# Attention and quantised feed-forward on one core: where the weights' turns stand in TensorE's step, and how the masks are built

## What was changed

The weights' stages move two steps earlier. The three turns of weights, of which one stood at the end of an even step and two in the odd step after it, now all stand in the odd step: behind the scores, behind the first half of the weighing, and behind the turned scores. The turn of the hidden tile stands ahead of the second half of the weighing. On ScalarE the copy of the values moves from ahead of the exponentials to the end of the step. Two of the three small operations on the block scales of the weights move from VectorE to GpSimd. GpSimd builds half of two masks at once and the other half after the first layer norm's factors; the third mask is a scaled copy by ScalarE. TensorE waits for the masks ahead of its first scores, no longer ahead of its first turn.

```diff
-W_LOAD = 4
-W_MAXIMA = 6
-W_FACTORS = 6
-W_NORM = 6
-W_POWERS = 7
-W_ROUND = 7
-W_BACK2 = 8
-W_CLAMP = 8
-W_TURN0 = 8
-W_TURN1 = 9
-W_TURN2 = 9
+W_LOAD = 2
+W_MAXIMA = 4
+W_FACTORS = 4
+W_NORM = 4
+W_POWERS = 5
+W_ROUND = 5
+W_BACK2 = 6
+W_CLAMP = 6
+W_TURN0 = 7
+W_TURN1 = 7
+W_TURN2 = 7
...
-CONSTS = 20
+CONSTS = 15
...
         @block.tensor
             pe.wait_ge(identb_ready, 3)
-            pe.wait_ge(consts_ready, CONSTS)
-            pe.wait_ge(picks_ready, 1)
...
             def scores(n):
                 u = n % 2
+                if n == 0:
+                    pe.wait_ge(consts_ready, CONSTS)
+                    pe.wait_ge(picks_ready, 2)
...
-            steps([(SCORE, scores), at(W_TURN1, turn_weights, 1), (TURN_Q, turn_q), at(WEIGH, weigh, 0),
-                   at(W_TURN2, turn_weights, 2), (TURN_K, turn_k), (SCORE, turned_scores),
-                   (SCORE, turn_maxima), (SCORE, mask_turned), (SCORE, subtract_maxima),
-                   at(WEIGH, weigh, 1), at(W_TURN0, turn_weights, 0), (TURN_H, turn_hidden)])
+            steps([(SCORE, scores), at(W_TURN0, turn_weights, 0), (TURN_Q, turn_q), at(WEIGH, weigh, 0),
+                   at(W_TURN1, turn_weights, 1), (TURN_K, turn_k), (SCORE, turned_scores),
+                   at(W_TURN2, turn_weights, 2), (SCORE, turn_maxima), (SCORE, mask_turned),
+                   (SCORE, subtract_maxima), (TURN_H, turn_hidden), at(WEIGH, weigh, 1)])
...
         @block.scalar
+            def scale_mask(n):
+                if n > 0:
+                    return
+                act.wait_ge(consts_ready, CONSTS)
+                nc.scalar.activation(masked_t, future_t, ACT.Copy, scale=MASKED / 100 / -ABSORB
+                                     ).then_inc(picks_ready, 1)
...
-            steps([(HIDDEN, hidden), at(W_TURN1, copy_weights, 1), (TURN_Q, copy_q),
-                   (NORMALISE, normalise), at(W_TURN2, copy_weights, 2), (TURN_K, copy_k),
-                   (WIDEN_H, widen), (COPY_VALS, copy_values), (SCORE, copy_maxima), (SCORE, exponentials),
-                   at(W_TURN0, copy_weights, 0), (TURN_H, copy_hidden)])
+            steps([(HIDDEN, hidden), at(W_TURN0, copy_weights, 0), (TURN_Q, copy_q),
+                   (NORMALISE, normalise), at(W_TURN1, copy_weights, 1), (TURN_K, copy_k),
+                   (WIDEN_H, widen), (TURN_K, scale_mask), (SCORE, copy_maxima), at(W_TURN2, copy_weights, 2),
+                   (SCORE, exponentials), (TURN_H, copy_hidden), (COPY_VALS, copy_values)])
...
         @block.gpsimd
-            def build_masks(n):
+            def build_masks(r):
+                rows = slice(r * HD, (r + 1) * HD)
...
+            def more_masks(n):
                 if n > 0:
                     return
-                pool.wait_ge(consts_ready, 8)
                 pool.wait_ge(shift_ready, 1)
...
+                build_masks(2)
+                build_masks(3)
                 pool.wait_ge(consts_ready, CONSTS)
+
+            pool.wait_ge(consts_ready, 7)
+            build_masks(0)
+            build_masks(1)
+            pool.wait_ge(consts_ready, 11)
...
+            def weight_factors(n):
+                if n % 2:
+                    return
+                i = n // 2
+                wait(pool, wy_ready, i * KINDS)
+                pool.wait_ge(ws_steps, i * 4 + 2)
+                nc.gpsimd.tensor_scalar(winv[:, :], wpow[:, :], -1.0, INV_BITS, ALU.mult, ALU.add
+                                        ).then_inc(ws_steps, 1)
+                wait(pool, wq_ready, i - 1)
+                nc.gpsimd.tensor_scalar(wfac[:, i % 2, :], wpow[:, :].bitcast(F32), 16.0, None, ALU.mult
+                                        ).then_inc(ws_steps, 1)
...
             steps([(OUT, add_attention), at(W_BACK2, round_weights_back, 2), (ROUND_H, round_hidden),
+                   (W_FACTORS, weight_factors),
                    at(W_NORM, normalise_weights, 0), at(W_NORM, normalise_weights, 1),
...
-                   at(W_ROUND, round_weights_back, 1), (INV_ROOT, inverse_root), (MASKS, build_masks)])
+                   at(W_ROUND, round_weights_back, 1), (INV_ROOT, inverse_root), (MASKS, more_masks)])
```

More of the change, by code:

```diff
@@ L558, in _ @@
             nc.gpsimd.memset(future_t[:, :, :], 0.0).then_inc(consts_ready, 1)
-            nc.gpsimd.memset(masked_t[:, :, :], 0.0).then_inc(consts_ready, 1)
             nc.gpsimd.memset(limit[:, :], -MASKED).then_inc(consts_ready, 1)
-            pool.wait_ge(consts_ready, 7)
+            pool.wait_ge(consts_ready, 6)
             nc.gpsimd.affine_select(out=limit[:, :], in_=limit[:, :], compare_op=ALU.is_ge,
@@ L564, in _ @@
                                     ).then_inc(consts_ready, 1)
-            def build_masks(n):
+            def build_masks(r):
+                rows = slice(r * HD, (r + 1) * HD)
+                nc.gpsimd.affine_select(out=future_s[rows, :, :], in_=future_s[rows, :, :],
+                                        compare_op=ALU.is_ge, fill=-ABSORB, base=0,
+                                        pattern=[[-HD, HG], [1, P]], channel_multiplier=-1
+                                        ).then_inc(consts_ready, 1)
+                nc.gpsimd.affine_select(out=future_t[rows, :, :], in_=future_t[rows, :, :],
+                                        compare_op=ALU.is_ge, fill=-ABSORB, base=0,
+                                        pattern=[[HD, HG], [-1, P]], channel_multiplier=1
+                                        ).then_inc(consts_ready, 1)
+            def more_masks(n):
                 if n > 0:
                     return
-                pool.wait_ge(consts_ready, 8)
                 pool.wait_ge(shift_ready, 1)
[L571 to L581, removed]
+                build_masks(2)
+                build_masks(3)
                 pool.wait_ge(consts_ready, CONSTS)
+            pool.wait_ge(consts_ready, 7)
+            build_masks(0)
+            build_masks(1)
+            pool.wait_ge(consts_ready, 11)
             def inverse_root(n):
@@ L769, in weight_maxima @@
                 dve.wait_ge(w_in, (i + 1) * 16 * KINDS)
+                wait(dve, ws_steps, i * 4)
                 nc.vector.tensor_reduce(wamax[:, :],
@@ L773, in weight_maxima, with weight_exponents @@
                                         ).then_inc(ws_steps, 1)
-            def weight_factors(n):
+            def weight_exponents(n):
                 if n % 2:
@@ L778, in weight_factors @@
                 i = n // 2
-                wait(dve, wy_ready, i * KINDS)
+                wait(dve, ws_steps, i * 4)
                 dve.wait_ge(ws_steps, i * 4 + 1)
@@ L782, in weight_factors @@
                                         ALU.bitwise_and).then_inc(ws_steps, 1)
[L783 to L788, removed]
             def element_powers(n):
@@ L828, in _ @@
                    (SHIFT2, shifts2), (SCORE, maxima), (SCORE, limit_maxima),
-                   (W_MAXIMA, weight_maxima), (W_FACTORS, weight_factors), (W_CLAMP, clamp_weights), (W_CLAMP, scale_weights),
+                   (W_MAXIMA, weight_maxima), (W_FACTORS, weight_exponents), (W_CLAMP, clamp_weights), (W_CLAMP, scale_weights),
                    (OUT, statistics2), (STATS, statistics), (OUT, mean_and_variance2),
```

## What the kernel has to compute

```python
def _quantize_mx(x, ebits, mfrac, emax_elem, max_norm):   # blocks of 32 along the last axis
    amax = jnp.max(jnp.abs(xb), axis=-1, keepdims=True)
    sexp = jnp.floor(jnp.log2(jnp.where(amax == 0, 1.0, amax))) - emax_elem
    scale = jnp.exp2(sexp)
    q = _quantize_elem(xb / scale, ebits, mfrac, max_norm) * scale
    ...

def _mx_linear(x, w):
    return jnp.einsum('bsh,oh->bso', _q_act(x), _q_w(w))

def _mha(q, k, v):                                        # 16 heads of 32
    scores = jnp.einsum('bhqd,bhkd->bhqk', qh, kh) / math.sqrt(hd)
    scores = jnp.where(causal[None, None], scores, -10000.0)
    attn = jax.nn.softmax(scores, axis=-1)
    ...

x = x + _mha(_layernorm(x), ctx, ctx)
h = _layernorm(x)
inter = jax.nn.silu(_mx_linear(h, w_gate)) * _mx_linear(h, w_up)   # 512 -> 2048
x = x + _mx_linear(inter, w_down)                                  # 2048 -> 512
```

## Where the time went without the edit

| | before |
|---|---|
| time, median of 3 (lowest to highest) | 786.43 us (786.24 to 787.48) |
| the profiled execution: its time, its span | 790.77 us, 788.8 us |
| TensorE busy, VectorE, ScalarE, GpSimd | 91%, 80%, 68%, 56% |
| 260.62 to 283.92 (two steps): TensorE, VectorE, GpSimd busy; granted clock | 21.41, 21.08, 17.74 of 23.30 us; 0.93 |
| 380 to 400: TensorE busy; granted clock | 14.66 of 20 us; 0.76 |
| 400 to 420: TensorE busy; granted clock | 7.17 of 20 us; 0.50 |
| 480 to 788 (feed-forward): TensorE busy; granted clock | 300.95 of 308 us; 0.99 |
| a tile of `ctx` from issue to landing | 2.9 us |

### Profiler output for the unedited kernel

The page is one execution under the profiler, slowest core; times in us unless marked ns, Lnnn a source line. Parts: engine busy times, 40 slices in busy tenths (PEclk is TensorE's granted clock), DMA queues, the critical chain, the costliest instruction groups (busy, mean ns, idle before and its releaser), DMA issues. The chain is left out here.

```text
span 788.8 us, 22751 instructions
## 1 busy us (share of the span) xinstructions
PE 718.7 (91%) x8759; PEld 496.6 (63%) x8800; DVE 628.0 (80%) x1425; ACT 533.9 (68%) x886; POOL 444.3 (56%) x456
## 2 busy tenths in 40 slices
PE   1899999999899988989838999999999999999996
PEld 1788888888888877878813444444444444444443
DVE  2566888888978899798685888888888888888886
ACT  2354656657666675666576777777777777777775
POOL 6276777777867778777752444444444444444442
PEclk9899999979989997999858999999999999999999
DMA  5122223321323320221000000000000000000001
GB/s 176 42 81 81 91 91 96 96 67 59 95 69 96 96 88 23 69 69 56 2 0 1 15 27 23 18 29 27 25 18 28 27 27 15 28 28 28 14 28 41
DMA packets 20987, 39.27 MB, mean 50 GB/s; under 512 B 2320, under 2 KB 2448, under 8 KB 20880
## 3 DMA queue, kind: packets, MB, share of 16 engines
q1 hardware_dynamic: 20880, 37.82, 14.8%
HBM read 29.43 MB, written 8.39 MB: 48 GB/s over the span
## 5 line engine op out<-in xcount | busy, mean ns | idle before, releaser
L957 POOL TENSOR_TENSOR fz<-inter,finv 128x512 fp8e4<-128x512 f32 x128 | 151.6, 1185 | 213.6 <-DVE finv L1006 213.6
L939 ACT ACTIVATE fzb<-fz 128x512 bf16<-128x512 fp8e4 x128 | 144.2, 1126 | 0.0
L428 PE MATMUL o_ps<-vals,pT 128*128 128x33 f32 x1024 | 132.0, 286 | 2.9 <-issue 2.8
L428 PEld LDWEIGHTS o_ps<-vals,pT 128*128 128x128 f32 x1024 | 128.5, 204 | 7.6 <-issue 3.9
L971 DVE TENSOR_TENSOR inter<-sg,u_ps 128x512 f32<-128x512 f32 x128 | 88.0, 688 | 56.3 <-ACT sg L926 50.3
L895 PE MATMUL g_ps<-gateT,hT 128*128 128x512 bf16 x497 | 130.0, 381 | 2.3 <-PEq L165 1.3
L913 PE MATMUL y_ps<-downT,iT 128*128 128x512 bf16 x499 | 130.9, 382 | 0.8 <-issue 0.2
L895 PE MATMUL u_ps<-upT,hT 128*128 128x512 bf16 x499 | 130.1, 380 | 0.7
L946 ACT ACTIVATE iT<-t_ps 128x512 bf16<-128x512 bf16 x128 | 76.4, 597 | 77.9 <-PE t_ps L903 77.9
L686 DVE TENSOR_REDUCE nmax<-s_ps 128x8 f32<-128x1024 f32 x64 | 75.3, 1218 | 28.3 <-PE s_ps L381 28.3
L646 POOL TENSOR_TENSOR wy<-wM,wy 128x512 f32<-128x512 bf16 x48 | 54.6, 1166 | 73.0 <-DVE wM L806 73.0
(11 more groups left out here) (89 smaller groups left out, 1222.3 us busy)
## 6 DMA issues: line engine op xcount, KB each, us to landing
x<-x_dram SPq DMA_DIRECT2D x32, 256.0 KB, 2.7
ctx<-ctx_dram SPq DMA_DIRECT2D x32, 256.0 KB, 2.9
out_dram<-y SPq DMA_DIRECT2D x32, 256.0 KB, 2.0
wraw<-w_gate_dram SPq DMA_DIRECT2D x16, 256.0 KB, 3.4
wraw<-w_up_dram SPq DMA_DIRECT2D x16, 256.0 KB, 3.7
wraw<-w_down_dram SPq DMA_DIRECT2D x16, 256.0 KB, 4.4
ident<-identity_dram SPq DMA_DIRECT2D x1, 64.0 KB, 1.9
```

The source lines that it names most:

```text
L428: mm = nc.tensor.matmul(outputs[:, head // HO, head % HO, :], pT[:, (n * 2 + half) % HALVES, r, g, :], vals[:, u, head, :], start=True, st ...
L939: nc.scalar.activation(blocks_last(zb[:, s, :]), z8[:, c % 3, :].rearrange("p (b j) -> p j b", b=NB), ACT.Copy).then_inc(zb_ready, 1)
L957: nc.gpsimd.tensor_tensor(z8[:, c % 3, :].rearrange("p (b j) -> p b j", b=NB), inter[:, s, :].rearrange("p (b j) -> p b j", b=NB), inv[:, ...
```

## On the chip

Run time went up by 4.8%.

The changed kernel took 822.83 us (median of 4 runs, 817.9 to 829.0) against 786.34 us (median of 4, 781.91 to 787.48) of the kernel before: a ratio of 1.0479, 95% interval 1.0393 to 1.0564. (Medians are taken over all runs of a kernel, ratios and their intervals over the runs within 1.5% of its fastest.) The profiled execution took 817.9 us, with a span of 816.1 us. Where the time went is seen when the span is cut at the same events of both traces (the 2nd and the 32nd tile's scores, and the first product of the feed-forward phase); the third column is a kernel of the experiments.

What follows compares the result with a forecast made beforehand. TensorE sets the pace in the steady steps (21.41 of 23.30 us busy, VectorE 21.08), chains of waits at start and end of attention. Sum: 786.4 - 5 (start) - 6 (steady) - 8 (end) = 767 us, range 755 to 780.

Steps and rivals of the forecast that it cites:

- 0.75 us in 16 even steps, 12 us: Steady steps: later load of ctx lands at 276.6, the turn of the keys wants it at 275.85; 0.75 us each.
- I count 6 us net gain: Steady steps: net gain of 6 us, from about 12 us of removed waits set against late loads.
- the time at the lower clock: Steady steps: some time at the lower clock goes along with the removed waits; no size given.
- about 12 us for the waits between the turns in one bank and for the first turn's operand: Steady steps: waits of 8.6 us in one bank and 5.9 us for an operand; about 12 us go.
- the forecast of 7 us: Start: masks in two parts let TensorE's first turn begin near 8.6 instead of 15.47, about 7 us less.
- the 5 us that were to be kept: Start: 5 us counted, after earlier weight loading and scaling ahead of a layer norm gives some back.
- the 8 us: End of attention: last weights' turns fall into the last scores' step, two drain steps free of weights, about 8 us.
- The prediction's strongest way to a slower kernel: Steady steps: late ctx stalls TensorE 1 us or more every step, lowering the clock; near 790 us; slower had chance 0.09.

## Looking back

### Why the prediction was wrong

**The main cause.** The kernel became 4.8% slower, 822.83 us, because one of its edits moved the copy of the values to the end of ScalarE's step, and the loads of the weights stand on the same queue behind a load of `ctx` that waits for that copy. They went out too late for VectorE, whose reduction of the weights then waited 28.9 us in 14 steps, where it had not waited before; VectorE read the attention outputs late, and TensorE, which needs those PSUM banks for the next weighing, waited 39.6 us in 14 steps. Undoing this edit alone brought 781.69 us. Doing it alone in the kernel before brought 818.59 us, 3.7% more. Leaving it in and only letting the weights' loads pass ahead of `ctx` brought 783.16 us, so late `ctx` and late values by themselves do not bring the loss. (The reverse, late weights' loads with the values early, came out at a third of VectorE's delay, 9.1 us, and showed no difference clear of noise.) Of the 31.6 us that the steady steps grew by, about 22 us are waits of TensorE, and about 9 us are its work at a lower granted clock (0.88 there, 0.91 before). With this one edit undone the kernel was only 0.5% faster than before, ratio 0.995, where the forecast of 767 us meant 2.5%: the other gains were counted too high as well.

**The failing step.** The prediction saw the dependence. It said that the load of `ctx` goes out later and that "the weights' loads behind it come as late for VectorE". Then it priced the first part alone: 0.75 us in 16 even steps, 12 us. Measured, the waits for `ctx` were 5.4 us in 8 steps. The weights' loads got no price, although VectorE stood in the same prediction as busy for 21.08 of 23.30 us: 2.2 us to spare in two steps, and the late loads took 2.1 us of every second step. The step "I count 6 us net gain" in the steady steps failed: from the second tile's scores to the last one's they took 377.3 us instead of 345.8. The 6 us had no sum behind them either: about 12 us of gain less 12 us for `ctx` leaves only the time at the lower clock, which had no price.

**What a wait costs.** One wait of 2.81 us was followed by 10.12 us of work at a granted clock of 0.53; two steps took 26.70 us where they had taken 23.07. The clock was no accident of that pair: behind each of the 13 waits of more than 1 us ahead of the weighing it was 0.50 to 0.79 in the next 8 us. In its sum the prediction counted time at the lower clock only as a gain. The Trainium skill, in "TensorE: Matmul & The Clock Gate", section "HAM oscillation — how this bites in real kernels", describes waits for DMA that let the clock fall tile by tile, so that each tile starts slow. This trace shows the same pattern, with the granted clock at 0.53 behind the wait and 1.00 in the even step ahead of it, though TensorE waited here for VectorE, which had waited for DMA.

**The turns.** The prediction counted about 12 us for the waits between the turns in one bank and for the first turn's operand (8.6 and 5.9 us). They did go, but were no gain. With the new places of the turns alone the kernel before took 785.42 us, ratio 0.9975 (0.9942 to 1.0008), and TensorE waited 22.3 us ahead of the weighing for VectorE's reading of the banks instead. TensorE's even step, now without a turn of weights, had become shorter than VectorE's list of that step: in the changed kernel with the copy put back it took 9.80 us, and VectorE 12.39 us from one reading of the banks to the next. The engine close behind took over. With the copy late, the places mattered more: with the turns back in the old ones the changed kernel had a ratio of 1.0108 to the kernel before, not 1.0479. Yet in the kernel before, with the same old places, the late copy cost 3.7%; why it cost less in the changed kernel stays open.

**The start.** The first turn began at 8.94 us instead of 15.47, and the first scores 6.1 us earlier, at 13.52 instead of 19.58; the forecast of 7 us held that far. Of the 5 us that were to be kept, 0.6 were left at the second tile's scores. VectorE takes its list in order, and the weights' stages, now two steps earlier and one of them with a wait of 2.16 us for GpSimd, stood ahead of the first maxima. These began at 20.95, where they had begun at 21.69 before, although the first scores were done at 15.57. That is read from the trace; no run tried it.

**The end.** The drain from the last scores to the feed-forward phase was to lose 8 us by having fewer turns of weights in it. The last turn of weights did run 5.0 us after the last scores began, where it had run 23.4 us after them, but the drain fell only from 41.4 to 37.2 us: the mechanism was right, the 8 us were 4.2.

**The way to the other side.** The prediction's strongest way to a slower kernel, late `ctx` in every step and 790 us, named the right edit and the wrong load. Its price does not come out of its own numbers either: 32 steps at 1.3 us are 41.6 us, which with the 5, 12 and 8 us of gains end at 803 us and not at 790.

### What to carry to other kernels

When a stage moves within an engine's list, follow its semaphore to every queue that waits for it, and price each transfer that stands behind that wait, not only the one that is waited for. A load that does not need that wait should stand ahead of the one that does. Where two engines are both busy for nine tenths of a step, a wait taken from the one is a gain only as far as the other has room, and it must be checked step by step: an average over two unlike steps hides it.

### What the runs showed of the hardware that was not expected

The queue of loads took its waits in order: the weights' loads, for whose own condition the queue shows no wait, went out only after the copy that the load ahead of them waited for (266.48 us behind a copy that ended at 266.03), and the queue's waits for that copy grew from 77.4 to 150.8 us. The Trainium skill, in "DMA: Bandwidth & Descriptors", section "Anatomy of one DMA — SWDGE (gpsimd) path", says that any semaphore wait happens on the issuing sequencer before dispatch. The runs agree for these loads, which SyncE issues: putting the weights' loads ahead of the waiting one was enough to free them, 783.16 us in place of 822.83.

The same VectorE scaling of the weights (128x1536) took a median of 1.69 us in the kernel before and 0.96 us in the changed one. In one step of each timeline, GpSimd divided the weights beside it in the first and worked on the small block scales in the second; no run isolated this. Of the two small operations that moved, both 128x48, one took a median of 0.18 us on VectorE and 1.02 us on GpSimd, the other 0.58 us and 0.39 us.
